# Moments stage of a two-bottleneck convolution kernel: one more quad on VectorE, another order of batches and conversions

**Profile.** One profiled execution on the slowest core, in us unless ns is written; L12 is line 12 of the kernel. 1 busy time (PEld: TensorE's weight loads), 2 busy tenths in 40 slices (PEclk: granted clock), 3 DMA queues, 4 the chain that ended last, 5 costly groups with the idle time before them and its releaser, 6 DMA issues.

```text
span 273.5 us, 4003 instructions
## 1 busy us (share of the span) xinstructions
PE 267.1 (98%) x1493; PEld 250.1 (91%) x1493; DVE 237.3 (87%) x388; ACT 198.9 (73%) x281; POOL 38.3 (14%) x38
## 2 busy tenths in 40 slices
PE   8999999999999999999999999999999999999993
PEld 4788886999999969997999999999999999999992
DVE  1788998999999769599899799998998997979794
ACT  3787866689778669579795856976967939483785
POOL 0000033000000039975001102002002000000010
PEclk9999999999999999999999999999999999999998
DMA  7999925000000010000000000050050050504286
GB/s 249 403 425 419 421 93 205 0 0 2 0 0 0 2 40 0 2 1 2 0 0 0 2 0 1 2 235 0 2 235 0 2 235 1 237 26 209 117 327 264
DMA packets 7875, 28.45 MB, mean 104 GB/s; under 512 B 1072, under 2 KB 4400, under 8 KB 7088
## 3 DMA queue, kind: packets, MB, share of 16 engines
q1 hardware_dynamic: 7568, 27.80, 25.5%
q10 hardware_dynamic: 288, 0.40, 0.4%
HBM read 15.35 MB, written 12.85 MB: 103 GB/s over the span
## 4 chain that ended last, share of the span: by engine, by line
PE 89%; SPq 2%; ACT 2%; DMA 2%; DVE 2%; issue 1%; DVEq 0%
PE ps L1216 36%; PE ps L1202 22%; PE ps L1205 11%; PE ps L1184 7%; PE ps L1175 3%; PE ps L1270 2%; DMA x<-x_dram 2%; PE ps L1264 2%; SPq L293 2%; PE ps L1286 2%; PE ps L1160 2%; ACT x L668 2%; PE ps L1165 2%; PE ps L1318 0%; DVE x L1044 0%
## 5 line engine op out<-in xcount | busy, mean ns | idle before, releaser
L602 ACT ACTIVATE x<-x,shift 128x784 f32<-128x784 f32 x32 | 30.0, 947 | 14.2 <-DVE x L1002 14.0
L1002 DVE SCALAR_TENSOR_TENSOR x<-ps,scale,x 128x784 f32<-128x784 f32 x32 | 32.2, 1026 | 0.7 <-PE ps L1205 0.6
L1216 PE MATMUL ps<-vh,wu0h 128*128 128x364 f32 (+1 forms) x96 | 32.3, 336 | 0.3 <-ACT vh L506 0.2
L1216 PE MATMUL ps<-vh,wu0l 128*128 128x364 f32 (+1 forms) x96 | 32.0, 333 | 0.0
L1216 PE MATMUL ps<-vh,wu1l 128*128 128x364 f32 (+1 forms) x96 | 32.0, 333 | 0.0
L1216 PE MATMUL ps<-vh,wu1h 128*128 128x364 f32 (+1 forms) x96 | 31.9, 333 | 0.0
L1007 DVE TENSOR_TENSOR xl<-x,xh 128x784 fp32r<-128x784 f32 x28 | 26.7, 988 | 6.0 <-ACT xh L609 6.0
L1216 PE MATMUL ps<-vl,wu0h 128*128 128x364 f32 (+1 forms) x96 | 30.8, 334 | 0.0
L1044 DVE SCALAR_TENSOR_TENSOR x<-ps,scal,x 128x784 f32<-128x784 f32 x28 | 28.7, 1024 | 0.1
L339 POOL TENSOR_TENSOR a2l<-y,a2h 128x784 fp32r<-128x784 f32 x6 | 11.5, 1917 | 72.6 <-ACT a2h L582 72.4
L609 ACT ACTIVATE xh<-x 128x1568 fp32r<-128x1568 f32 x14 | 21.1, 1508 | 0.7 <-PE ps L1205 0.5
(11 more groups left out here) (227 smaller groups left out, 722.9 us busy)
## 6 DMA issues: line engine op xcount, KB each, us to landing
x<-x_dram SPq DMA_DIRECT2D x12, 784.0 KB, 7.6
out_dram<-x SPq DMA_DIRECT2D x5, 1568.0 KB, 5.1
x<-x_dram SPq DMA_DIRECT2D x14, 196.0 KB, 4.7
out_dram<-x SPq DMA_DIRECT2D x7, 392.0 KB, 3.1
out_dram<-x SPq DMA_DIRECT2D x2, 784.0 KB, 3.3
raw<-w_dram SPq DMA_DIRECT2D x1, 1088.0 KB, 5.7
raw<-w_dram SPq DMA_DIRECT2D x1, 576.0 KB, 8.6
raw<-w_dram SPq DMA_DIRECT2D x2, 256.0 KB, 3.0
```

Source lines behind the costliest of these rows:

```text
L602: nc.scalar.activation(x_quad(q, c), x_quad(q, c), ACT.Relu, bias=shift3[:, c:c + 1]).then_inc(x1_ready, 1)
L1002: nc.vector.scalar_tensor_tensor(x_quad(q, c), ps[:, bank:bank + 2, 0:N], scale3[:, c:c + 1], x_quad(q, c), ALU.mult, ALU.add).then_inc(s_ ...
L1216: return nc.tensor.matmul(by_row(ps[:, bank, 0:N])[:, :, a:RW - b], wu[part][:, TILE[k] + dw, :], by_row(v[:, k, :])[:, :, b:RW - a], star ...
```

**Starting point.**

- median of 3 runs: 275.35 us (274.98 to 275.62)
- the profiled execution, own time: 275.2 us
- its span in the profile: 273.5 us
- granted TensorE clock, mean: 0.996
- busy: TensorE, VectorE, ScalarE, GpSimd: 98%, 87%, 73%, 14%

**Task.**

```python
out = relu(bn(conv1x1(x, w1) + b1, g1, be1))       # 512 -> 128 channels
out = relu(bn(conv3x3(out, w2) + b2, g2, be2))     # 128 -> 128
out = bn(conv1x1(out, w3) + b3, g3, be3)           # 128 -> 512, mean and variance over images and positions
x = relu(x + softplus(residual_scale) * out)
...                                                # second bottleneck: conv1x1, conv3x3, conv1x1, scale, bias, residual, relu
```

**Patch.** Quad 7 goes from ScalarE's list to the quads that GpSimd scales and VectorE rectifies. Thirteen batches stay, but the last two have three and two chunks instead of four and one. On ScalarE the conversion of batch 0 stands ahead of quad 2; on VectorE the subtraction of batch 0 stands ahead of the rectification of quad 3. The later quads move to other places between the batches, and TensorE interleaves turns and products in six groups instead of four.

```diff
-BATCHES = -(-CHUNKS // 4)
+BATCH_STARTS = (*range(0, CHUNKS - 4, 4), CHUNKS - 2, CHUNKS)
+BATCHES = len(BATCH_STARTS) - 1
...
-        POOL_RELU = (1, 3, 5)
+        POOL_RELU = (1, 3, 5, 7)
...
         def chunks(batch):
-            return range(4 * batch, min(4 * batch + 4, CHUNKS))
+            return range(BATCH_STARTS[batch], BATCH_STARTS[batch + 1])
...
             normalise2_first()
-            normalise2(ACT_RELU[1])
             for i in range(BATCHES):
                 turned_high(i)
+                if i == 0:
+                    normalise2(ACT_RELU[1])
                 if i == 2:
                     normalise2(ACT_RELU[2])
-                if i == 5:
+                if i == 6:
                     normalise2(ACT_RELU[3])
-                if i == 8:
-                    normalise2(ACT_RELU[4])
...
             rectify2(0)
-            rectify2(1)
             for i in range(BATCHES):
                 turned_low(i)
-                if i == 1:
+                if i == 0:
+                    rectify2(1)
+                if i == 2:
                     rectify2(2)
+                if i == 6:
+                    rectify2(3)
...
             turn(0)
             keep_warm(3, BANKS - 1)
-            for turns, products in ((range(1, 6), range(0, 2)), (range(6, 9), range(2, 5)), (range(9, 10), range(5, 8)), (range(10, 13), range(8, 13))):
+            for turns, products in ((range(1, 3), range(0, 1)), (range(3, 6), range(1, 3)), (range(6, 9), range(3, 6)), (range(9, 10), range(6, 7)),
+                                    (range(10, 12), range(7, 8)), (range(12, 13), range(8, 13))):
```

More of the change, by code:

```diff
@@ L243, in tile_landed @@
             return (x_tiles_loaded[u][c], 16) if u < XQ else landed(u)
-        POOL_RELU = (1, 3, 5)
+        POOL_RELU = (1, 3, 5, 7)
         ACT_RELU = tuple(q for q in range(Q) if q not in POOL_RELU)
-        def quads_of(batch):
-            return min((4 * batch + 4) * P - 1, CHUNKS * P - 1) // NQ + 1
         def chunks(batch):
-            return range(4 * batch, min(4 * batch + 4, CHUNKS))
+            return range(BATCH_STARTS[batch], BATCH_STARTS[batch + 1])
         SY, SZ, SX, SW = 0, 2, 4, 6
```

**Estimate beforehand.** ScalarE was taken to pace the moments stage, then VectorE, with TensorE bounding everything after. VectorE ending some 0.1 us later, offset by shorter last subtractions, summed to nothing within 0.2 us: 275.4 us, range 274.7 to 276.1.

**After the run.** The kernel needs nearly the same time, 0.32% more.

| | before | after |
|---|---|---|
| median, 7 runs each | 275.29 us | 276.00 us |
| ratio, 95% interval | | 1.0032 [1.0022, 1.0042] |
| the profiled execution: time, span | 275.2, 273.5 us | 276.12, 274.4 us |

The change costs 0.32%, 0.88 us by the ratio (0.61 to 1.16 by its interval; the two medians differ by 0.71). The first fence is the timeline of the changed kernel (start, duration, engine, line, operation, idle before and its releaser).

The account below looks back on a forecast made before the run.

Parts of the forecast that it names:

- GpSimd's fourth scale and shift into slack: In the moments stage, GpSimd's affine for quad 7, its fourth, was said to fall into slack, with no time counted.
- the way to the end: After the moments: TensorE bounds everything and hangs on their end, so a shift there should reach the end one for one.
- the moments stage would end within 0.2 us of before: Sum for the stage: VectorE some 0.1 us later, about as much given back by TensorE's last matmuls; nothing, within 0.2 us.
- The pace: From the last normalisation constants to the end of the moments: the limit passes from ScalarE to VectorE.
- some 0.2: New VectorE bubble at the stage's start: batch 0's subtraction can start at about 102.1 us, VectorE being free at 101.92.
- VectorE's stretch: VectorE's work in the moments stage: 11.48 us before; 11.41 without idling and with one more rectification, at best 0.07 earlier.
- the new batches and order move no work: In the moments stage, rearranging the batches was said to move no work: 49 chunks in 13 batches stay.
- the way to the other side: Strongest route to a slower kernel: stage ends 0.7 us later, 276.1 us; slower by over 0.2% had chance 0.20.
- the ring of buffers stalling: Near the stage's end, smaller groups of turns and products stall the four-buffer ring; ScalarE's last conversions wait, costing 0.7 us.

**Why the prediction of no change was wrong.**

**The main cause.** The kernel became 0.32% slower (276.00 us against 275.29; 0.88 us by the ratio) because the scale and shift of a fourth quad made the rest of GpSimd's list 1.00 us later, so that its split of the weight wd (the subtraction that gives the weight's low part) ran beside VectorE's subtraction for the variance of the third batch normalisation. Both of VectorE's inputs are in SBUF, and the split reads SBUF: VectorE's subtraction took 1.21 us instead of 0.16 and ended within 0.02 us of the split. The chain that ended last leads through it to the sums of conv 3; TensorE, waiting for those, lacked 0.79 us in the six microseconds from 119 us on, and its last matmul came 0.89 us later, counted from the start of the stage. With only the split moved behind other work the changed kernel took 275.00 us, 0.9993 [0.9984, 1.0002] of the kernel before, and the subtraction 0.16 us. With only GpSimd made 1 us later, the kernel before took 276.23 us, 1.0035 [1.0022, 1.0047], and the subtraction 1.10 us. The cause is shown from both sides. The Trainium skill, SBUF — State Buffer, section Who interferes with whom, says that a VectorE instruction with two SBUF inputs contends with a GpSimd instruction that reads SBUF, not with one that only writes. The runs agree with that rule: where GpSimd wrote zeros in place of the split, the subtraction took 0.16 us beside it.

**The step that failed.** The prediction put GpSimd's fourth scale and shift into slack, at no cost, and gave it no further look. For GpSimd's own deadline that held: before the change it waited 1.66 us for the batch-norm scale ahead of its next piece, more than the 1.00 us by which it became later. But idle time of an engine does not say what its instructions run beside. In the kernel before, the split ended at 116.15 us and the subtraction began at 116.14; any shift of less than the split's own 1.28 us had to bring the two together, and both rows stood in the timeline.

**Right: the stage and the way to the end.** The prediction said that the moments stage would end within 0.2 us of before and that TensorE would carry any shift of its end to the end of the kernel one for one. The stage ended 0.17 us earlier. TensorE's last matmul moved by as much as the first sum of conv 3 did, within 0.06 us, in all the kernels tried. The pace did pass from ScalarE to VectorE, which idled 0.17 us after its first rectification (forecast: some 0.2) instead of 0.97 in two waits. One term was a little off: VectorE's stretch was forecast at 11.41 us plus the 0.2, and so as 0.1 us longer than before; it took 11.41 with the idle time in it, 11.24 of it work, and was 0.07 shorter. The figure 11.41 is met by luck.

**Wrong in part: regrouping was taken as free.** The prediction said that the new batches and order move no work, and so counted only the handover of quad 7. With the order alone the stage took 14.12 us and the kernel 275.61; with quad 7 alone 14.09 us; with both 13.52, and 13.69 before. So each part, placed as it was in these runs, loses about 0.4 us by itself and they pay only together. What each loses to is read from the traces and was not tested by itself. With the order alone ScalarE, which still has quad 7, works without a gap where VectorE waits 0.71 us for it. With quad 7 alone VectorE waits as long, but there ScalarE itself waits 1.26 us for TensorE, whose old order puts the last turns behind products: the handover needs the new order.

**Wrong: the way to the other side.** The slower outcome, 276.1 us, was put on the ring of buffers stalling in the new order. In the changed kernel ScalarE's waits for TensorE near the end (0.30, 0.26 and 0.20 us) did not make the stage longer than before; the loss came 3 us behind the stage. That the time named there is close to the measured one is coincidence.

**The account.** In the traces, the change of the stage's length plus the hold (what the variance's two instructions took over 0.33 us) gives the shift of the last matmul to 0.03 us, each against the kernel before, in us; the times by the ratios agree to 0.15 us, within their intervals.

| | stage + hold | last matmul | time by the ratio |
|---|---|---|---|
| the change | -0.17 + 1.05 = +0.88 | +0.89 | +0.88 |
| the kernel before, GpSimd 1 us later | -0.01 + 0.94 = +0.93 | +0.92 | +0.96 |
| the order alone | +0.43 | +0.45 | +0.39 |
| quad 7 alone | +0.40 + 0.47 = +0.87 | +0.84 | +0.99 |
| the changed kernel, split in halves | -0.18 + 1.00 = +0.82 | +0.84 | +0.91 |
| the changed kernel, split moved | -0.18 | -0.16 | -0.19 |

**What to carry to other kernels.**

Before a piece of work goes to GpSimd "into slack", slide the whole rest of its list by that time and look what VectorE does beside each piece that reads SBUF; a small VectorE instruction with two inputs in SBUF, on the critical chain, can lose the whole rest of a long GpSimd one. In a profile such a hold is no idle time and has no row among the waits: it is an instruction of the usual shape with an unusual duration that ends with the other engine's, so compare durations line by line. A cure is to reorder the list that has slack, here one weight split put 8 us later.

**What the runs showed of the hardware.**

- A hold lasted until the GpSimd instruction under way ended, and the next VectorE instruction could meet the next one: with the split in two halves the subtraction took 0.66 us and the `tensor_scalar` behind it 0.67 us in place of 0.17, though that has one tensor input. The Trainium skill, SBUF — State Buffer, section Who interferes with whom, says that `tensor_scalar` without an accumulated output can also contend for the ports that the two engines share; the trace agrees. Cutting GpSimd's work finer gained nothing (1.0033 against 1.0032).
- It works both ways: where VectorE's two subtractions of 128x784 came first, GpSimd's took 3.50 us instead of 1.86.
- A hold off the critical chain cost nothing: in the kernel before, a pair of such subtractions at 126.25 us took 2.43 us; with the split moved there they took 1.85 and GpSimd's instruction beside them 3.49, and the time stayed (1.0001).
